# Two-layer graph network on one core: index tables built earlier, index work two steps later, a lead step for nodes, and half of the dst rows normalised by ScalarE

**Profiler page.** How to read it: one execution, slowest core, us unless ns; L and a number is a source line. 1 busy time by engine, 2 the same in 40 slices (tenths; PEclk the granted TensorE clock), 3 DMA queues, 4 the chain that set the end, 5 groups by cost and what they waited for, 6 DMA issues and landing times. The chain is left out here.

```text
span 1212.0 us, 21385 instructions
## 1 busy us (share of the span) xinstructions
PE 815.5 (67%) x5377; PEld 668.2 (55%) x5377; DVE 935.5 (77%) x3889; ACT 751.5 (62%) x1995; POOL 765.4 (63%) x810
## 2 busy tenths in 40 slices
PE   1488777878778787878785367776575666666630
PEld 1477667767677676677674245554454445444420
DVE  3788999999999999999986568887666666666620
ACT  0598787878777777877872157777555555545520
POOL 7577566565656656666500077777777777777774
PEclk9999999999999999999996569899878787878765
DMA  5278787777777877787754133333222222322210
GB/s 153 74 256 282 247 271 241 262 253 240 267 245 246 265 259 240 251 268 243 250 184 134 46 108 103 99 99 97 84 86 86 85 86 84 85 84 79 75 42 27
DMA packets 138726, 199.55 MB, mean 165 GB/s; under 512 B 23890, under 2 KB 94679, under 8 KB 138608
## 3 DMA queue, kind: packets, MB, share of 16 engines
q1 hardware_dynamic: 113392, 149.31, 37.9%
q0 software_dynamic: 25216, 48.88, 13.8%
HBM read 110.50 MB, written 90.42 MB: 166 GB/s over the span
## 5 line engine op out<-in xcount | busy, mean ns | idle before, releaser
L541 POOL DMA_INDIRECT xs<-in_x,gsrc x197 | 187.6, 952 | 163.3 <-ACT snorm L872 113.4
L571 POOL DMA_INDIRECT x1s<-x_rows,gx x197 | 190.9, 969 | 151.7 <-DMA x_rows<-xdst 92.0
L578 POOL DMA_INDIRECT out_x<-xdst,sidx x197 | 194.2, 986 | 60.0 <-issue 60.0
L547 POOL DMA_INDIRECT xdst<-in_x,gdst x197 | 189.6, 962 | 60.0 <-issue 60.0
L862 ACT ACTIVATE nnorm<-xn,nmr,rstd 128x128 f32<-128x128 f32 x392 | 160.4, 480 | 0.0
L890 ACT ACTIVATE hT<-bank 128x512 f32<-128x512 f32 (+1 forms) x198 | 111.7, 586 | 66.3 <-PE bank L631 60.7
L825 PE MATMUL bank<-msg,same 128*128 128x128 f32 x394 | 92.8, 322 | 88.0 <-ACT msg L973 83.6
L825 PEld LDWEIGHTS bank<-msg,same 128*128 128x128 f32 x394 | 71.0, 220 | 141.7 <-issue 139.7
L753 PE MATMUL bank<-mg,sel 128*128 128x129 f32 x394 | 92.3, 318 | 79.5 <-DVE sel L1253 51.1
L676 PE MATMUL bank<-src_w,hT 128*128 128x128 f32 x784 | 111.9, 288 | 23.5 <-DVE xn L1167 23.5
L1393 DVE BATCH_NORM_STATS2 stats<-x1s 128x6 f32<-128x128 f32 x197 | 42.9, 280 | 108.8 <-DMA x1s<-x_rows,gx 108.8
(11 more groups left out here) (196 smaller groups left out, 2252.5 us busy)
## 6 DMA issues: line engine op xcount, KB each, us to landing
xn<-in_x SPq DMA_DIRECT2D x49, 512.0 KB, 3.7
x_rows<-xn SPq DMA_DIRECT2D x49, 512.0 KB
out_x<-xn SPq DMA_DIRECT2D x49, 512.0 KB
edge_attr_transposed<-eaT SPq DMA_DIRECT2D x49, 256.0 KB, 4.9
drow<-mirrored_dst SPq DMA_DIRECT2D x98, 128.0 KB, 3.4
x_rows<-xdst SPq DMA_DIRECT2D x49, 256.0 KB
eaT<-edge_attr_transposed SPq DMA_DIRECT2D x49, 256.0 KB, 3.7
eab<-in_edge_attr SPq DMA_DIRECT2D x48, 256.0 KB
```

The costliest lines, as they stand in the source:

```text
L541: pool.indirect_dma_start(xs[:, b, t, :], None, x, bass.IndirectOffsetOnAxis(gsrc[:, k:k + 1], 0)).then_inc(got_src[b], 16)
L547: pool.indirect_dma_start(xdst[:, k, :], None, x, bass.IndirectOffsetOnAxis(gdst[:, k:k + 1], 0)).then_inc(got_dst[b], 16)
L571: pool.indirect_dma_start(x1s[:, r, t, :], None, x1_rows, bass.IndirectOffsetOnAxis(gx1[:, k:k + 1], 0)).then_inc(got_x1[r], 16)
L578: pool.indirect_dma_start(out, bass.IndirectOffsetOnAxis(sidx[:, k:k + 1], 0), xdst[:, k, :], None, bounds_check=N - 1, oob_is_err=False). ...
```

**Starting point.**

| | us |
|---|---|
| median of 3 runs | 1216.27 (1216.06 to 1218.91) |
| the profiled execution | 1213.82 |
| its span in the profile | 1212.0 |
| VectorE (DVE) busy | 935.5 (77%) |
| TensorE (PE) busy | 815.5 (67%) |
| GpSimd (POOL) busy | 765.4 (63%) |
| ScalarE (ACT) busy | 751.5 (62%) |

**Task.**

```python
edge_index = jnp.stack([src, dst])
h = jnp.maximum(_layernorm(x), 0.0)
# layer 0: attention over the edges of each dst node
hh = h @ w.T ; rh = edge_attr @ w_r.T
e = leaky_relu((hh @ att_w[:d])[src] + (hh @ att_w[d:2*d])[dst] + rh @ att_w[2*d:])
ex = exp(e - segment_max(e, dst)[dst])
alpha = ex / segment_sum(ex, dst)[dst]
agg = segment_sum(alpha[:, None] * (hh[src] + rh), dst)
x = x + relu(where(deg > 0, agg + h @ loop_w, hh))
# layer 1: filtered messages
h = jnp.maximum(_layernorm(x), 0.0)
W = ssp(ssp(edge_attr @ w1.T + b1) @ w2.T + b2)       # ssp(z) = softplus(z) - log 2
x = x + segment_sum((h[src] @ fc1_w.T) * W, dst)
```

**Patch.** The loads of the dst runs' neighbouring columns go ahead of the weights. VectorE makes the first 16 steps of the run tables first and the weight tables afterwards; the other 17 run-table steps move to the end of step 0. The first stage begins with step -1, which handles a set of nodes and no edges; the other 48 node sets are spread over steps 0 to 49. The index work (`mark_ahead`, `distances`, `mark_side`, `counts` and the loads for it) runs two steps behind the group, and so do `read_counts`, `find_x1_rows` and `split_bias`. Of the four dst tiles of a group, VectorE normalises two and ScalarE two. ScalarE's carry copies and evictions stand in another order. The changes of signature that follow from step -1 (`first`) are left out here.

```diff
+INDEX_LAG = 2
+ACT_DST = 2
...
+    FIRST = -1
+    LATE_NODES = 0
+    free = GN - 1 - LATE_NODES
+    node_steps = [FIRST] + [(i * GE) // free for i in range(free)] + [GE + i for i in range(LATE_NODES)]
+    assert len(node_steps) == GN == len(set(node_steps))
+    node_at = {c: n for n, c in enumerate(node_steps)}
+    SETS = max(GE - 1, max(node_steps)) + 1
+    assert SETS >= GE and SETS + 1 < END
+
+    def part(c):
+
+        return (0 if c in node_at else NT), (LT if 0 <= c < GE else NT)
+
+    def dst_act(g):
+
+        return sum(max(nt(i) - ET + ACT_DST, 0) for i in range(g))
+
+    def dst_dve(g):
+
+        return tiles_to(g) - dst_act(g)
...
+            sp.wait_ge(s_pads, 5)
+            edges_of(pre_i, dst, 0, 0, HT - 1, s_rows, 1)
+            edges_of(pre_i, dst, 1, HT - 1, LATE + 1, s_rows)
+
+            def column_of(tile, p0, h, first, count):
+                sp.dma_start(tile[p0:p0 + count, h:h + 1], bass.AP(dst.tensor, first, [[TE, count], [1, 1]]),
+                             allow_slow_non_contiguous=True).then_inc(s_rows, 16)
+
+            column_of(prev_i, 1, 0, TE - 1, HT - 1)
+            column_of(prev_i, 0, 1, HT * TE - 1, LATE + 1)
+            column_of(next_i, 0, 0, TE, HT)
+            column_of(next_i, 0, 1, (HT + 1) * TE, LATE)
+
             for n, a in enumerate((w, w_r, loop_w, fc1_w, w1, w2)):
...
-            load_src(0)
-            load_parts(0)
             load_fresh(0)
-            for c in range(END + 1):
+            for c in range(FIRST, END + 1):
                 load_rows(summed_at.get(c + 1))
                 store_x1(summed_at.get(c - 1))
-                load_src(c + 1)
-                if c + 2 < GE:
+                load_src(c + 1 - INDEX_LAG)
+                if 2 <= c + 2 < GE:
                     load_edges(c + 2)
                 store_ea(c)
                 store_nodes(c - 1)
-                load_parts(c + 1)
+                load_parts(c + 1 - INDEX_LAG)
                 if c > 0 and c % BATCH == 0:
                     load_fresh(c // BATCH)
-                load_nodes(c + 3) if c > 0 else None
+                if c - 1 in node_at:
+                    load_nodes(node_at[c - 1] + 4)
...
+                pe.wait_ge(s_nd, dst_dve(g + 1))
+                wait(pe, s_nda, dst_act(g + 1))
...
-                counts(c - 1, shared)
+                counts(c - INDEX_LAG - 1, shared)
                 sum_tile(gc, 0)
                 if edges:
                     turn_ea(c)
                 softmax_mid(c)
+                turn_nodes(c, 0)
                 if edges:
-                    turn_nodes(c, 0)
                     pair(c, 0)
                 sum_tile(gc, 1)
                 if edges:
                     pair(c, 1)
-                    distances(c)
-                    turn_nodes(c, 1)
+                distances(c - INDEX_LAG)
+                turn_nodes(c, 1)
+                if edges:
                     pair(c, 2)
                 sum_tile(gc, 2)
                 if edges:
                     pair(c, 3)
-                    node_half(c, 0)
+                node_half(c, 0)
                 sum_tile(gc, 3)
                 softmax_late(c)
...
+            def normalize_dst(g):
+                if g < GE and nt(g) > ET - ACT_DST:
+                    b = g % 2
+                    act.wait_ge(s_newt, 5 * (g - FIRST + 1))
+                    wait(act, s_tp, turned(g - 1, 1) if g else 0)
+                    for t in range(ET - ACT_DST, nt(g)):
+                        i = NT + ET + t
+                        act.activation(dnorm[:, t, :], xdst[:, tiles_to(g) + t, :], ACT.Identity,
+                                       bias=nmr[:, b, i:i + 1], scale=rstd[:, b, i:i + 1]).then_inc(s_nda, 1)
...
-            for g in range(2):
-                guess_rstd(g, s_mom, s_lnv, s_guess, 0, LT)
-            normalize_src(0)
-            normalize_nodes(0, 0)
-            normalize_nodes(0, 1)
-            for c in range(END):
+            guess_rstd(FIRST, FIRST, s_mom, s_lnv, s_guess, *part(FIRST))
+            normalize_nodes(FIRST, 0)
+            normalize_nodes(FIRST, 1)
+            guess_rstd(FIRST + 1, FIRST, s_mom, s_lnv, s_guess, *part(FIRST + 1))
+            for c in range(FIRST, END):
...
+                normalize_dst(c + 1)
+                carry(gc, 2)
+                evict_pair(c, 2)
                 normalize_nodes(c + 1, 0)
                 evict(c, 4)
+                carry(gc, 3)
+                evict_pair(c, 3)
                 normalize_nodes(c + 1, 1)
-                evict_pair(c, 2)
-                carry(gc, 2)
-                evict_pair(c, 3)
-                if c + 2 < GE:
-                    guess_rstd(c + 2, s_mom, s_lnv, s_guess, 0, LT)
-                carry(gc, 3)
+                if c + 2 < SETS:
+                    guess_rstd(c + 2, FIRST, s_mom, s_lnv, s_guess, *part(c + 2))
...
             run_tables()
-            step_tables()
-            row_tables()
-            assert ran[0] == 33
...
+            def weight_tables():
+
+                dve.wait_ge(s_w, 16 * 9)
+                dve.wait_ge(s_const, 10)
+                setup(v.tensor_copy(loop_ext[:, 0:D], wload[:, 2, :]))
...
+                    for t in range(min(nt(g), ET - ACT_DST)):
...
+            node_stats(FIRST)
+            step_moments(FIRST)
+            src_stats(0)
+            weight_tables()
+            newton(FIRST, FIRST, s_guess, s_newt, *part(FIRST), nothing)
+            dst_stats(0)
+            node_stats(0)
+            step_moments(0)
+            for c in range(FIRST, END):
                 before, after = summed_at.get(c - 1), summed_at.get(c + 1)
                 weights(before)
-                if c == GE + 1:
+                if c == GE + INDEX_LAG + 1:
                     read_counts()
 
                 def between(k):
-                    (lambda: take_scores(c - 1), lambda: mark_ahead(c, 0), lambda: mark_ahead(c, 1),
+                    (lambda: take_scores(c - 1), lambda: mark_ahead(c - INDEX_LAG, 0), lambda: mark_ahead(c - INDEX_LAG, 1),
                      lambda: set_ones(c - 1))[k]()
 
                 invert(before)
                 take_shares(before)
-                if c + 1 < GE:
-                    newton(c + 1, s_guess, s_newt, 0, LT, between)
+                if c + 1 < SETS:
+                    newton(c + 1, FIRST, s_guess, s_newt, *part(c + 1), between)
                 else:
                     for k in range(4):
                         between(k)
@@ -1373,15 +1426,19 @@
                 normalize(c + 1)
                 combine(c - 1, 1)
                 softmax_mid(c)
-                if c + 2 < GE:
-                    edge_stats(c + 2)
-                    node_stats(c + 2)
-                    edge_moments(c + 2)
-                mark_side(c)
+                src_stats(c + 2)
+                dst_stats(c + 2)
+                node_stats(c + 2)
+                step_moments(c + 2)
+                mark_side(c - INDEX_LAG)
                 select(after)
                 combine(c, 0)
                 softmax_late(c)
-                if c == GE + 1:
+                if c == 0:
+                    step_tables()
+                    row_tables()
+                    assert ran[0] == 33
+                if c == GE + INDEX_LAG + 1:
                     find_x1_rows()
                     split_bias()
```

**Outcome.** The edit saved 2.7% of the run time.

| | before | changed |
|---|---|---|
| median | 1216.16 us | 1183.70 us |
| spread | 1213.19 to 1218.91, 4 runs | 1179.88 to 1187.18, 4 runs |
| ratio | | 0.9731, 95% interval 0.9709 to 0.9753 |
| span of the profiled execution | 1212.0 us | 1178.1 us |
| first gather of stage two | 696.46 us | 661.97 us |

The account below looks back on a forecast made before the run. VectorE was taken as the limit of stage one, with stage two unchanged. Terms 26 + 3 + 8 + 3 - 2 = 38 us take 1216 to about 1179 us; predicted 1180 us, range 1168 to 1196.

Parts of the forecast that it names:

- The step of 12.0 us: Full steps of stage one: each should become 12.0 us, from 12.5 us before.
- Two fewer tiles on VectorE: Steady steps of stage one: two fewer dst tiles free about 0.52 us of VectorE per step, 26 us over 50.
- The earlier carries: Stage one: take a wait out of TensorE's chain and keep the weights' inversion from waiting; no separate size given.
- The opposite case: Stage one: ScalarE's in-order waits for TensorE's sums give 13.3 us steps, about 1240 us; slower was given 0.04.
- The head: Start of kernel: early column loads remove an 8.87 us wait, 17 table steps go into step 0; 8 us net.
- One node set fewer: Full steps of stage one: one node set moves into a lead step that the head has room for; 3 us.
- The tail: End of stage one: later index and bias work half hides behind carries, 3 us, less 1 to 2 us after step 49.

**Why the prediction came out near the time, and which terms were wrong.**

Predicted were 1180 us with a range of 1168 to 1196; measured were 1183.7. The step of 12.0 us came out too (11.97 in the profiled execution). The total held, and the reason given for its largest term did not.

**Main cause.** 24.9 of the 32.5 us come from two parts of ScalarE's change, the second of which pays only with the first: the small copies that carry the sums from tile to tile, and the evictions beside them, moved from behind the eight node activations to ahead of and between them, and two of four dst tiles moved from VectorE to ScalarE. With both undone and the rest of the change kept the kernel took 1208.6 us; with the order alone 1193.3; with the tiles alone 1231.1, slower than the kernel before (1215.9 beside it); with both 1183.7.

**Two fewer tiles on VectorE shorten each of 50 steps by 0.52 us, 26 us.** VectorE's own saving was sized well: its work per step fell from 11.89 us in the kernel with the new order and all dst tiles on VectorE to 11.31 us in the changed one. The failed step was taking an engine at 96% for the one that sets the period, so that whatever leaves it is gained. With the order of before, the same saving lengthened the step from 12.50 to 13.06 us and VectorE idled 1.70 us of it. In the new order the tiles brought 9.6 us of run time, because they fill a wait: without them ScalarE waited 33.0 us in 400 for TensorE ahead of the third carry, with them 1.1.

The Trainium skill, Perfetto Trace Analysis, section Identifying the Most-Contended Engine, says to optimise the engine of highest occupancy first; here occupancy named VectorE, and the order of ScalarE's small copies was worth more (15.3 us alone) than the work taken from VectorE. The Trainium skill, the same page's section Optimization Strategy, says to find the gaps on that engine and what blocks it. In the kernel before, VectorE's longest wait between 200 and 600 us was for TensorE's transposes of the scores:

```profile
DVE zraw L1208 <- PE bank L714: 6.9, 6, 1.4
```

These transposes stand in TensorE's order just behind the fourth sum tile, so the gap leads to the second limit, and it is gone in the changed kernel.

**The earlier carries take a wait out of TensorE's chain and keep the inversion of the weights from waiting.** The first half is true, and was given no time in the sum; it was worth 15.3 us with all dst tiles on VectorE and 47.4 us with two on ScalarE. In the old order the fourth sum tile on TensorE waits for a carry that ScalarE copies after its eight node activations; the next rows' transposes stand behind that tile, and ScalarE waits for the transposes. In the kernel with the old order and shared tiles this ring took 12.85 us from one such carry to the next at 413 us, with 2.37 us of waiting on TensorE and 1.50 on ScalarE. The two dst activations (0.87 us) stand inside it. The kernel before already had the sign of it, a carry on ScalarE and the fourth sum product on TensorE:

```profile
406.62 0.25 ACT L909 COPY mg<-bank 1x129 f32<-1x129 f32 x1
...
406.97 0.46 PE L753 MATMUL bank<-mg,sel 128*128 128x129 f32 x2 [1.27 <-DVE sel L1253]
```

Between 200 and 600 us there were 32 such waits, 41.6 us in all. The profile puts 30 of them, 38.3 us, down to VectorE's selections, but those that the product needs had been built a step earlier, and all 32 waits ended 0.10 us after the end of a carry copy. The second half was worth nothing: before the change the inversion waited only 0.3 us in 400 for a carry.

**The opposite case, that carries ahead of the node activations make ScalarE wait in order.** In the changed kernel it did not come: ScalarE's waits for sums were 15.5 us in 400, against 21.2 before. With the new order and all dst tiles on VectorE it did come, 47.4 us in 400 (1.4 us per step), and that kernel was still 15.3 us faster than with the old order, with ScalarE busy 312 of 400 us. The risk lay the other way, in carries left behind.

**The head gives 8 us.** Group 5 started 8.9 us earlier. That depends on the columns being loaded early: loaded late, with all else as changed, group 5 started 12.3 us later and the kernel took 1197.1 us. With both parts of ScalarE's change undone, 6.9 us of the whole were left, close to this term alone.

**One node set fewer in the full steps gives 3 us.** Not found. Without the lead step the kernel took 1182.65 us against 1183.70, within the spread. Runs that spread by 5 to 7 us do not settle whether a smaller saving is there.

**The tail gives 3 us less 2.** From group 49 to the first gather it took 61.24 us instead of 62.82: 1.6 us gained, near the net of 1. With the index work in its own step again and all table steps ahead it took 63.35 us. But the index and bias steps (644.31 to 650.13) were again followed without a wait by the next den, so how much of them hid behind the carry is not shown.

So 26 + 3 + 8 + 1 = 38 stood against about 25 for ScalarE's parts together, 7 for the rest. (1216 less 38 is 1178; the prediction wrote 1179 and then 1180.) The 26 us credited to the tiles alone were about what tiles and order made together. That the two sizes agree is luck: by the same reasoning the tiles without the new order would have been worth 26 us, and they cost 22.5.

**What to carry to other kernels.**

When an engine is 96% busy and the others below 80%, as here, a second ring of in-order engines can be a few tenths of a microsecond behind it; before moving work to another engine, follow the chain from that engine's last small copy through whoever waits for it, and put such copies ahead of long work. Test a two-part change in all four corners: here, with the rest of the change in place, one part alone is a gain of 15 us, the other alone a loss of 22, and both together a gain of 25. Loads that the first table step needs belong ahead of bulk loads when that step stands first in the engine's order.

**What the runs showed of the hardware that I had not expected.**

A wait of 2.4 us on TensorE was followed by a lower clock. In the kernel with ScalarE's copies in their old order and two dst tiles on ScalarE, windows of one step and a part of the next (start:end, length, busy us of PE, PEld, DVE, ACT and POOL, granted clock, DMA share, GB/s):

```profile
409.00:413.40 4.40, 2.18 (x20) 1.99 (x18) 3.79 (x15) 4.40 (x14) 3.33 (x4) 1.00 0.98 372
413.40:417.60 4.20, 4.05 (x26) 3.87 (x27) 2.86 (x16) 2.26 (x8) 3.14 (x4) 0.66 0.68 201
417.60:426.00 8.40, 6.42 (x51) 5.78 (x50) 7.96 (x32) 7.80 (x22) 4.32 (x5) 0.97 0.85 283
```

After 4.4 us in which TensorE was busy 2.18, the granted clock was 0.66 over the next 4.2 us, a mean of 1.2 and 2.4 GHz, and four transposes of the src rows took 1.05 us (at 414.74), with the next four beginning 0.84 us after them. The changed kernel's took 0.60 us, with the next four 0.44 us after them:

```profile
396.50 0.60 PE L666 MATMUL bank<-ident,snorm 128*128 128x128 f32 x4
396.94 0.60 PE L666 MATMUL bank<-ident,dnorm 128*128 128x128 f32 x4
```

It was not this step alone: between 200 and 600 us, of the src transposes that were directly followed by another, 50 of 93 ran at the slower pace (0.21 us to the next instead of 0.11), against 18 of 96 in the kernel before and 15 of 102 in the changed one. The mean clock between 400 and 600 us was 0.92 in that kernel and 0.97 in the changed one. These transposes lie in the ring, so a slower clock lengthens it further; how much of the 47.4 us between these two kernels is clock, no run separates. The Trainium skill, TensorE: Matmul & The Clock Gate, section Part 1: The HAM clock gate, says that this gate passes the clock at one of two rates, 1.2 or 2.4 GHz, depending on how busy the engine has been; the two paces of the transposes, 0.84 and 0.44 us for four, fit that.
